# Values' product of the first layer in fp32 from one copy of the turned probabilities; an adding gather

**Profiler page.** How to read it: one execution, slowest core, us unless ns; L and a number is a source line. 1 busy time by engine, 2 the same in 40 slices (tenths; PEclk the granted TensorE clock), 3 DMA queues, 4 the chain that set the end, 5 groups by cost and what they waited for, 6 DMA issues and landing times. The chain is left out here.

```text
span 2682.7 us, 37731 instructions
## 1 busy us (share of the span) xinstructions
PE 2333.5 (87%) x12950; PEld 1850.9 (69%) x12950; DVE 2059.2 (77%) x3555; ACT 1824.7 (68%) x4187; POOL 238.3 (9%) x231
## 2 busy tenths in 40 slices
PE   6998889965399993899998999994299999999998
PEld 4665666643277773788887888884277778778777
DVE  4556666644388887899997999996987988989875
ACT  3566565642277772798887888896875766767754
POOL 1111111121200003010000101001300000000000
PEclk7689787767699995899998999997599999999999
DMA  8000000000665625000000000000000000000003
GB/s 317 1 1 1 1 1 1 1 0 2 233 223 182 222 105 200 1 1 1 1 1 36 9 9 9 1 9 24 12 24 17 24 21 20 21 20 24 21 9 126
DMA packets 33921, 129.67 MB, mean 48 GB/s; under 512 B 5466, under 2 KB 7539, under 8 KB 29060
## 3 DMA queue, kind: packets, MB, share of 16 engines
q1 hardware_dynamic: 29124, 110.49, 11.7%
q0 software_dynamic: 4608, 16.78, 1.6%
HBM read 161.33 MB, written 40.89 MB: 75 GB/s over the span
## 5 line engine op out<-in xcount | busy, mean ns | idle before, releaser
L1370 DVE CUSTOM_DVE_ANT_0 a_probs<-psum,mask 128x1024 f32<-128x1024 f32 x256 | 310.5, 1214 | 53.9 <-PE psum L1266 53.8
L1379 DVE TENSOR_TENSOR a_PT_lo<-psum,a_PT_hi 128x512 fp32r<-128x512 f32 x512 | 328.6, 683 | 14.1 <-ACT a_PT_hi L1181 14.0
L1181 ACT ACTIVATE a_PT_hi<-psum 128x512 fp32r<-128x512 f32 x512 | 277.1, 592 | 84.3 <-PE psum L1278 84.1
L1171 ACT ACTIVATE a_probs<-a_probs,a_smin 128x1024 f32<-128x1024 f32 x256 | 294.6, 1151 | 27.5 <-DVE a_smin L1370 27.5
L1278 PE MATMUL psum<-ident,a_probs 128*128 128x128 f32 x2048 | 277.6, 278 | 17.4 <-DVE a_PT_lo L1379 15.6
L1278 PEld LDWEIGHTS psum<-ident,a_probs 128*128 128x128 f32 x2048 | 234.0, 142 | 67.1 <-issue 32.4
L1295 PE MATMUL psum<-a_PT_hi,a_V 128*64 128x256 f32 x1024 | 278.2, 299 | 1.4 <-DVE a_PT_lo L1379 1.4
L1824 DVE TENSOR_TENSOR We_lo<-We_raw,We_hi 128x2048 fp32r<-128x2048 f32 x92 | 209.8, 2292 | 60.0 <-ACT We_hi L1658 59.9
L1295 PE MATMUL psum<-a_PT_lo,a_V 128*32 128x256 f32 x1024 | 236.3, 280 | 0.0
L1658 ACT ACTIVATE We_hi<-We_raw 128x2048 fp32r<-128x2048 f32 x92 | 176.2, 1918 | 78.4 <-PE psum L1727 56.2
L1979 ACT ACTIVATE f_v<-f_raw,f_inv 128x128 f32<-128x128 bf16 x512 | 156.1, 390 | 45.3 <-PE psum L2091 37.9
(11 more groups left out here) (300 smaller groups left out, 5269.1 us busy)
## 6 DMA issues: line engine op xcount, KB each, us to landing
We_raw<-in_we SPq DMA_DIRECT2D x92, 1024.0 KB
f_raw<-in_w SPq DMA_DIRECT2D x56, 256.0 KB, 2.6
e_hs<-e_slots SPq DMA_DIRECT2D x23, 512.0 KB, 3.4
e_results<-e_y SPq DMA_DIRECT2D x23, 512.0 KB, 2.6
X<-in_x SPq DMA_DIRECT2D x8, 512.0 KB, 8.2
out_x<-X SPq DMA_DIRECT2D x8, 512.0 KB, 2.6
f_x<-out_x SPq DMA_DIRECT2D x8, 512.0 KB, 6.6
out_x<-f_x SPq DMA_DIRECT2D x8, 512.0 KB
```

The costliest lines, as they stand in the source:

```text
L1171: act.activation(Pb[:, w % NPB, :], Pb[:, w % NPB, :], ACT.Exp, scale=-1.0, bias=smin[:, n % 2, h:h + 1], accum_out=rsum[:, n % 2, h:h + 1 ...
L1181: act.activation(PTh[j][:, 4 * half:4 * half + 4, h % 2, :], bank[4 + half].rearrange("p (c q) -> p c q", q=P), ACT.Copy).then_inc(done, 1)
L1370: dve.tensor_tensor_reduce(Pb[:, w % NPB, :], sc, mask[:, n % TB], -1.0, 3e38, ALU.add, ALU.min, smin[:, n % 2, h:h + 1]).then_inc(s_m, 1)
L1379: dve.tensor_tensor(PTl[j][:, c, h % 2, :], bank[4 + half].rearrange("p (c q) -> p c q", q=P), PTh[j][:, c, h % 2, :].bitcast(F32), ALU.su ...
```

**Timings so far.**

| what | value |
|---|---|
| time, median of 3 (lowest to highest) | 2682.57 us (2675.5 to 2685.56) |
| the profiled execution | 2684.42 us |
| its span | 2682.7 us, 37731 instructions |
| TensorE busy, whole span | 2333.5 us (87%) |
| VectorE busy | 2059.2 us (77%) |
| ScalarE busy | 1824.7 us (68%) |
| GpSimd busy | 238.3 us (9%) |

**Computes.**

```python
# first layer, 16 heads of 16
scores = jnp.einsum('bqhd,bkhd->bhqk', q, k) / np.sqrt(HD)
scores = jnp.where(tril, scores, -1e+30)
p = jax.nn.softmax(scores, axis=-1)
o = jnp.einsum('bhqk,bkhd->bqhd', p, v)
# experts: each row goes to two of eight, and half of the sum of both results is added to X
```

**Change tried.** The first layer keeps one fp32 copy of the values (`V0`) and one fp32 copy of the turned probabilities (`PT`, by ScalarE); the low parts of both and VectorE's two subtractions are gone. The values' product is one fp32 matmul for each 128 keys, its result has 16 rows for a head, and `turn_back` becomes a transpose. After the experts, the second gather of a tile adds into the tile of the first, three tiles later in GpSimd's list, and VectorE adds one tile to X in place of two. The diff is cut to its core; semaphore counts and names are left out.

```diff
@@ -132,11 +132,10 @@
         kT = r0.take("kT", [P, NH0 // 2, KR * P], F32R)
-        V0s = r0.take("V0s", [P, KR, NH0, 2, HD0], F32R)
+        V0 = r0.take("V0", [P, KR, NH0, HD0], F32)
         Pb = r0.take("Pb", [P, 4, S], F32)
-        PT = r0.take("PT_hi", [P, 2, S], F32R)
-        PTl = r0.take("PT_lo", [P, 2, S], F32R)
-        OT0 = [r0.take(f"OT{j}", [2 * HD0, 2, P], F32) for j in range(2)]
+        PT = r0.take("PT", [P, 2, S], F32)
+        OT0 = [r0.take(f"OT{j}", [HD0, 2, P], F32) for j in range(2)]
         smin = r0.take("smin", [P, TB, NH0], F32)
@@ -435,7 +433,7 @@
                     act.wait_ge(s_pv, TB * NH0)
-                act.activation(V0s[:, n % KR, :, 0, :], src[:, 0:H].rearrange("p (h d) -> p h d", d=HD0), ACT.Copy).then_inc(done, 1)
+                act.activation(V0[:, n % KR], src[:, 0:H].rearrange("p (h d) -> p h d", d=HD0), ACT.Copy).then_inc(done, 1)
@@ -461,18 +459,18 @@
-            def high(u):
+            def turned_probs(u):
                 nk = (u // NH0 % TB + 1) * P
                     act.wait_ge(s_pv, u - 1)
-                act.activation(PT[:, u % 2, 0:nk], bank[2 + u % 2][:, 0:nk], ACT.Copy).then_inc(s_ph, 1)
+                act.activation(PT[:, u % 2, 0:nk], bank[2 + u % 2][:, 0:nk], ACT.Copy).then_inc(s_pts, 1)
                     act.wait_ge(s_ob, g - 1)
-                act.activation(OT0[g % 2][:].rearrange("p h q -> p (h q)"), bank[4][0:2 * HD0, 0:2 * P], ACT.Copy
+                act.activation(OT0[g % 2][:].rearrange("p h q -> p (h q)"), bank[4][0:HD0, 0:2 * P], ACT.Copy
                                ).then_inc(s_ot, 1)
@@ -641,14 +639,8 @@
                 for c in range(t + 1):
-                    V = V0s[:, (n - t + c) % KR, h]
-                    steps = [(o[0:2 * HD0, cols], V.rearrange("p s d -> p (s d)"), PT), (o[0:HD0, cols], V[:, 0, :], PTl)]
-                    last = c == t
-                    if t == 0:
-                        steps = [(o[0:2 * HD0, cols], V.rearrange("p s d -> p (s d)"), PTl)] + steps[:1]
-                    for dst, vals, pt in reversed(steps) if last and t else steps:
-                        ins = pe.matmul(dst, vals, pt[:, u % 2, c * P:c * P + P], start=c == 0 and pt is (PT if t else PTl),
-                                        stop=last and pt is PT)
+                    ins = pe.matmul(o[0:HD0, cols], V0[:, (n - t + c) % KR, h, :], PT[:, u % 2, c * P:c * P + P],
+                                    start=c == 0, stop=c == t)
                 ins.then_inc(s_pv, 1)
@@ -656,8 +648,8 @@
                     h = 2 * g % NH0 + e
-                    ins = pe.matmul(bank[4][:, 2 * P + h * HD0:2 * P + h * HD0 + HD0], OT0[g % 2][:, e, :], back0[:],
-                                    start=True, stop=True)
+                    ins = pe.transpose(bank[4][:, 2 * P + h * HD0:2 * P + h * HD0 + HD0], OT0[g % 2][:, e, :],
+                                       ident[0:HD0, 0:HD0])
                 ins.then_inc(s_ob, 1)
@@ -805,12 +796,6 @@
                 ins.then_inc(sm[s]["yn"], 1)
-
-            def vlo(s, n, part):
-                    bk, _, before, _ = uses["qkv", 0, n, 1]
-                    dve.wait_ge(s_read[bk], before + 1)
-                    dve.tensor_tensor(V0s[:, n % KR, :, 1, :], bank[bk][:, 0:H].rearrange("p (h d) -> p h d", d=HD0),
-                                      V0s[:, n % KR, :, 0, :].bitcast(F32), ALU.subtract).then_inc(s_read[bk], 1)
@@ -856,12 +841,6 @@
-            def low_probs(u):
-                nk = (u // NH0 % TB + 1) * P
-                dve.wait_ge(s_ph, u + 1)
-                dve.tensor_tensor(PTl[:, u % 2, 0:nk], bank[2 + u % 2][:, 0:nk], PT[:, u % 2, 0:nk].bitcast(F32), ALU.subtract
-                                  ).then_inc(s_pts, 1)
-
             def finish(n):
@@ -1501,7 +1478,7 @@
     rg = k.Region(wring_at)
-    got = [[rg.take(f"e_got{t}_{i}", [P, D], F32) for i in range(2)] for t in range(NT)]
+    got = [rg.take(f"e_got{t}", [P, D], F32) for t in range(NT)]
     HT0 = [k.Region(wring_at + 2 * RING * D * 4 * b).take(f"e_HT{b}", [P, KD, S], F32) for b in range(B)]
@@ -1611,12 +1588,24 @@
             pool.wait_ge(s_used, NS * NU)
-            for t in range(NT):
-                for i in range(2):
-                    pool.indirect_dma_start(out=got[t][i][:], out_offset=None, in_=Ys,
-                                            in_offset=bass.IndirectOffsetOnAxis(sloti[:, i, t:t + 1], 0)
+            def gather(t, i):
+                if i:
+                    pool.wait_ge(s_got[t], 16)
+                    pool.indirect_dma_start(out=got[t][:], out_offset=None, in_=Ys,
+                                            in_offset=bass.IndirectOffsetOnAxis(sloti[:, 1, t:t + 1], 0),
+                                            compute_op=ALU.add).then_inc(s_got[t], 16)
+                else:
+                    pool.indirect_dma_start(out=got[t][:], out_offset=None, in_=Ys,
+                                            in_offset=bass.IndirectOffsetOnAxis(sloti[:, 0, t:t + 1], 0)
                                             ).then_inc(s_got[t], 16)
-                if t == 5:
+
+
+            for t in range(NT + 3):
+                if t < NT:
+                    gather(t, 0)
+                if t >= 3:
+                    gather(t - 3, 1)
+                if t == 8:
                     nxt.first_rstd(pool)
@@ -1830,12 +1819,9 @@
                 dve.wait_ge(s_got[t], 32)
-                for i in range(2):
-                    if i:
-                        dve.wait_ge(s_add, 2 * t + 1)
-                    dve.scalar_tensor_tensor(out=X[:, t], in0=got[t][i][:], scalar=half[:], in1=X[:, t],
-                                             op0=ALU.mult, op1=ALU.add).then_inc(s_add, 1)
-                dve.wait_ge(s_add, 2 * t + 2)
+                dve.scalar_tensor_tensor(out=X[:, t], in0=got[t][:], scalar=half[:], in1=X[:, t],
+                                         op0=ALU.mult, op1=ALU.add).then_inc(s_add, 1)
+                dve.wait_ge(s_add, t + 1)
                 for i in range(2):
...
```

More of the change, by code:

```diff
@@ L176, in build @@
         nsinb = r0.take("nsinb", [P, NT, HD0 // 2], F32)
-        back0 = r0.take("back0", [2 * HD0, HD0], F32)
         STAGES = [("stats", 0, -21, 1), ("rstd", 0, -20, 1), ("norm", 0, -19, 1), ("hT", 0, -18, 2),
                   ("y", 0, -15, (0,)), ("y", 0, -14, (1,)), ("yst", 0, -13, 1), ("yrs", 0, -12, 1), ("yn", 0, -11, 1),
-                  ("ynT", 0, -9, 2), ("qkv", 0, -8, (0,)), ("qkv", 0, -7, (1,)), ("rope", 0, -7, 1), ("vlo", 0, -6, 1),
+                  ("ynT", 0, -9, 2), ("qkv", 0, -8, (0,)), ("qkv", 0, -7, (1,)), ("rope", 0, -7, 1),
                   ("hi", 0, -6, 1), ("lo", 0, -5, 1), ("lo2", 0, -4, 1), ("qT", 0, -3, 2), ("kT", 0, -2, 2),
@@ L221, in build @@
                 before = read_[bk]
-                read_[bk] += 2 if (name, part) == ("qkv", 1) else READERS[name]
+                read_[bk] += READERS[name]
                 uses[name, s, n, part] = bk, written[bk], before, read_[bk]
@@ L239, in build @@
         s_qr, s_hi, s_lo, s_lo2 = [sem(n) for n in "roped stack_hi stack_lo stack_lo_copied".split()]
-        s_S, s_sm, s_p, s_pt, s_ph, s_pts, s_pv, s_ot, s_ob, s_ri, s_ya = [
-            sem(n) for n in ("scores masked probs probsT_product probsT_hi probsT_lo pv "
+        s_S, s_sm, s_p, s_pt, s_pts, s_pv, s_ot, s_ob, s_ri, s_ya = [
+            sem(n) for n in ("scores masked probs probs_turned turned_probs_copied pv "
                              "outputs_copied outputs_turned sums_inverted att_done").split()]
@@ L390, in angles @@
                 need("trig_and_small")
-                act.wait_ge(s_cdve, 14)
+                act.wait_ge(s_cdve, 13)
                 act.activation(sinb[:], ang[:], ACT.Sin).then_inc(s_cact, 1)
@@ L536, in _ @@
                 if 0 <= slot - 3 < U:
-                    high(slot - 3)
+                    turned_probs(slot - 3)
                 if 0 <= slot - 1 < U:
@@ L564, in y @@
                 if n == 0 and s == 0 and part == 0:
-                    pe.wait_ge(s_cdve, 4)
+                    pe.wait_ge(s_cdve, 3)
                 if part == 0:
@@ L750, in weights @@
                 const(dve.tensor_copy(identr[:], ident[:]))
-                const(dve.tensor_tensor(back0[:], ident[0:2 * HD0, 0:HD0], ident[0:2 * HD0, HD0:2 * HD0], ALU.add))
                 for s in range(2):
@@ L773, in angles @@
                 const(dve.tensor_scalar(turn[:], turn[:], np.pi / 2, None, ALU.add))
-                assert count == 14
+                assert count == 13
             def stats_(s, n, part):
@@ L968, in xst @@
                 dve.bn_aggr(meanvar[:, n], stats[:, n])
-            does = {"stats": stats_, "norm": norm, "yst": yst_, "yn": yn_, "rope": rope, "vlo": vlo, "lo": lo, "kT": keys, "ab": ab, "pos": pos,
+            does = {"stats": stats_, "norm": norm, "yst": yst_, "yn": yn_, "rope": rope, "lo": lo, "kT": keys, "ab": ab, "pos": pos,
```

(4 more changed lines are left out.)

**Forecast.** TensorE was taken to pace the first layer, VectorE the additions. Product 0, turn back -15 to -22, additions -8 to -10, some lost in waits: 26 us off 2682.57, about 2657 us, 8 times in 10 between 2625 and 2692.

**Outcome.** The kernel needs nearly the same time, 0.36% less.

| | before | with the change |
|---|---|---|
| time, median (lowest to highest), 20 runs each | 2682.3 us (2672.87 to 2692.78) | 2674.11 us (2659.43 to 2686.4) |
| ratio, 95% interval | 1 | 0.9964 (0.9949 to 0.9978) |
| profiled execution | 2684.42 us | 2662.8 us |
| first product of the experts starts | 724.2 us | 711.2 us |
| first gather issued | 1020.7 us | 1007.7 us |

The ratio is worth 9.7 us (6 to 14).

The account below looks back on a forecast made before the run.

Parts of the forecast that it names:

- The product does not get lighter: First layer, values' product: 640 records of 128 columns as before, 128 us before and after (span 105 to 173), 0 us.
- The rival that the prediction named: First layer's product 45 us dearer at 270 ns records, 22 returned, late adding gathers eat 10: 2706 us; slower had 0.12.
- TensorE sets the pace: First layer, 460 to 530 us: TensorE busy 64.84 of 70 us, so VectorE's 128 subtractions taken off are mostly slack.
- The turn back saves 22 us, 15 to 22 of it in the time: First layer: it loses 128 of 256 records, 49.3 us becomes about 27; counted as -15 to -22 in the sum.
- Eight additions fewer save 8 to 10 us: After the experts, VectorE without a gap: eight of 16 additions go, at 1.44 us or less each, if gathers keep up.
- Some of it is lost in waits on ScalarE: Taken off the summed savings of the whole change, as waits on ScalarE; no size of its own given.

**Why the prediction missed the size.**

The prediction took 26 us off; the ratio gives 9.7 (0.9964), so the direction was right and the size was not. The main cause is the values' product: plain fp32 takes more of TensorE than the high and low parts did, 111.2 us in place of 78.0. What gain is left is mostly the gather's, about 7 us; the first layer's part alone gave 3.5 us, not apart from none. That the sum was not further off is partly luck: the turn back's line gave 29 us in place of 22, and records that were not touched got shorter at a higher granted clock, which was not in the sum.

**"The product does not get lighter", 0 us: this is the step that failed.** It put the product at 128 us before and after. A record is one entry of TensorE in the trace; the product had 640 before the change, one with the high and one with the low part of the probabilities by turns, and has 640 after. The 128 us of before came from the busy times of two groups (74.4 us for 320 high records and 47.2 for 288 of the low). But each record starts while the one ahead is still shown as running, so the two groups count that overlap twice. Asked for the whole line, 45 us to the experts' first product, the trace of the kernel before gives (length, busy time of TensorE and of its weight loads, granted clock, DMA):

```profile
45.00:724.20 679.20, 78.03 (x640) 54.07 (x640) 0.74 0.08 30
```

and the kernel with the first layer's part alone, for its product:

```profile
45.00:720.30 675.30, 111.19 (x640) 57.75 (x640) 0.79 0.08 30
```

So a record went from 122 to 174 ns, and the product got 33 us heavier. The span given for the new product, 105 to 173 us, held 111; what was wrong is what it was compared with. The rival that the prediction named, a slower kernel at 2706 us, put the product at 45 us more, nearer to the 33 measured, though by a dearer new record and not by a cheaper old one; the kernel still got faster, as the turn back's line gave more than the 22 us set against it there and the gathers kept most of their gain. The clock hides part of the difference in the product, as it was lower before. Six records each in two stretches with a granted clock of 1.00, the upper of its two levels (2.4 GHz), compare without that. The timeline of the kernel before (start, length, engine, record; x2 is two records), high and low parts by turns, six from 469.76 to 470.30 us:

```profile
469.76 0.25 PE L650 MATMUL psum<-PT_hi,V0s 128*32 128x128 f32 x1
469.84 0.22 PE L650 MATMUL psum<-PT_lo,V0s 128*16 128x128 f32 x1
469.91 0.22 PE L650 MATMUL psum<-PT_hi,V0s 128*32 128x128 f32 x1
469.96 0.28 PE L650 MATMUL psum<-PT_lo,V0s 128*16 128x128 f32 x2
470.08 0.22 PE L650 MATMUL psum<-PT_hi,V0s 128*32 128x128 f32 x1
```

and the first layer's part alone, three fp32 products as six records:

```profile
463.05 0.83 PE L642 MATMUL psum<-PT,V 128*16 128x128 f32 x6
```

0.54 us against 0.83 for the same three blocks of keys. The Trainium skill, "FP8 and Floating Point Precision", section TensorE Precision Notes, puts true fp32 at four passes through the array. The trace shows two records for each product, each dearer than a record of the parts in fp32r, and 1.42 times the time for the line; passes are not seen in it. The Trainium skill, "Perfetto Trace Analysis", section Identifying the Most-Contended Engine, calls matmul busy time no good measure of how close TensorE is to its roofline, because pipelined instructions look smaller in the trace. No run here measures that; here pipelined records looked larger, once two groups were added up: 131 us (the 32 low records of the first tiles took 9.2) where the line held 78.

**TensorE sets the pace: right, with its waits beside it.** From 45 us to the experts' first product TensorE was busy (the third number) in the kernel before, with the first layer's part alone, and with the whole change but the turn back as an fp32 product:

```profile
45.00:724.20 679.20, 528.54 (x2538) 363.73 (x2538) 379.13 (x977) 351.09 (x814) 119.89 (x146) 0.74 0.08 30
```

```profile
45.00:720.30 675.30, 524.81 (x2411) 323.73 (x2410) 322.19 (x840) 349.50 (x812) 122.59 (x146) 0.79 0.08 30
```

```profile
45.00:734.70 689.70, 548.48 (x2540) 348.85 (x2539) 322.28 (x841) 350.68 (x814) 121.34 (x146) 0.79 0.08 30
```

The stage got 3.9 us shorter, TensorE's busy time fell by 3.7, and its idle time stayed at 150.7 and 150.5 us. With the turn back as a product the busy time is 20 us over that of before and the stage 10.5 us longer. What was put back on TensorE showed in the time only in part: as an fp32 product the turn back's line held 25.7 us more and the kernel was 17 us slower (10 to 24); with each transpose issued twice the line held 10.4 us more and the kernel was 1.3 us slower, not apart from none. VectorE lost 57 us of work in the stage, and TensorE's idle time stayed as it was. So this relief brought nothing that can be seen, as the prediction had it, though not only because it was slack: one wait took another's place, as shown below.

**The turn back saves 22 us, 15 to 22 of it in the time: right in the time, and 29 us on its line.** The line fell from 49.3 to 20.2 us, and with an fp32 product put back in its place (45.4 us) the changed kernel took 17 us more (10 to 24). With 3.5 us for the whole first layer, the values' product and what goes with it cost about 17 - 3.5 = 13 us of time; no run has the new product as the only edit. The line itself costs 33 more, and records that were not touched gave some back: the transposes of the probabilities went from 77.8 to 71.1 us and the scores from 66.5 to 61.3, at a granted clock of 0.79 in place of 0.74.

How much the clock gave back no run shows by itself, but single runs point to it. At 0.898 and 0.899 over the whole span the kernel with the first layer's part alone took 2688.2 and 2687.6 us; the one run of the kernel before at 0.898 took 2672.6. At their usual clocks (medians 0.904 and 0.892) the first is 3.5 us ahead. So at like clock the first layer's part seems to cost time, and the higher clock that came with it to pay for that.

**Eight additions fewer save 8 to 10 us: nearly right.** With the adding gather alone the kernel was 12 us faster (7 to 17). In the six profiles with it the stretch from the first gather to the first scores was 47.1 to 48.2 us, against 54.3 in the two without: about 7 us. From the experts' first product to the end those six took 1951 to 1954 us, the two without 1959 and 1960. The additions themselves fell from 23.0 to 12.2 us, 10.8 less; what is missing are waits for gathers. The view of the gathered tile before:

```profile
L1616 POOL DMA_INDIRECT e_got<-e_results,e_sloti x16: 937/942/1567, 1020.7 to 1046.2; - x16
...
DMA to landing us min/median/max: 4.6/5.9/8.8
```

and with the gather alone changed, where VectorE (L1845) waits four times:

```profile
L1617 POOL DMA_INDIRECT e_got<-e_results,e_sloti x8: 1539/1605/1758, 1017.3 to 1038.2; - x8
...
  DVE X L1845: 3.7, 4
...
DMA to landing us min/median/max: 4.5/8.6/15.3
```

**"Some of it is lost in waits on ScalarE": not the turn back's gain.** What TensorE waited for did change. Before (us in total, times, longest):

```profile
PE psum L703 <- DVE od L886: 23.3, 14, 3.2
...
PE psum L650 <- ACT OT L475: 18.8, 19, 3.2
```

With the first layer's part alone:

```profile
PE psum L642 <- ACT OT L473: 44.3, 25, 3.8
...
PE psum L695 <- DVE od L865: 1.6, 2, 0.8
```

The wait for VectorE's `od` went as VectorE got lighter, the wait for ScalarE's copy of the outputs took its place, and the sum is nearly the same (42.1 and 45.9 us). So what VectorE's relief could have given went there, and the prediction had counted nothing for it. A kernel that gives the outputs a second place, so that this copy isn't waited for, took 2624.88 us, 50 us under the change. So that wait is dear, but it is not where the turn back's gain went: with the turn back made dear again the wait was still 37.2 us and the time rose all the same.

**What to carry to other kernels.**

Before a product's form is exchanged, ask for the busy time of its whole line, or count starts on the timeline: two groups of pipelined records that alternate count their overlap twice, here 131 us for 78. One fp32 product in place of two fp32r ones relieves the engines that made the parts, not TensorE; here it took 1.42 times the time. A wait that grows is not by itself the cause: add up all idle time of the pacing engine first, and look for a second place for its result when it waits for a copy. Compare runs at like clock as well: two kernels with nearly the same time can have got it at different clocks.

**What was not expected of the hardware.**

- The turn back with 256 records took 45.4 us as fp32 products and 30.2 as transposes, with the same weights and 16 columns: 177 ns for a record against 118, so an fp32 product is dearer for each record too.
- An adding gather took 1.60 us of GpSimd to issue (median), a plain one 0.94 to 0.96, and the median of the 16 landings went from 5.9 to 8.6 us.
- The granted clock of the first layer was 0.74 before and 0.79 with its part of the change alone, with nearly the same busy time of TensorE (528.5 and 524.8 us). Why is open. Over single runs of the change the clock of the whole span went from 0.899 at 2686.4 us to 0.913 at 2659.4.
